# Early-fusion attention on one core: VectorE's program reordered within an image, row tiles merged in scaling and residual adds

## The chip, the cores and the metric

The kernel runs on one core of one Trainium2 chip. The metric is the device time of one execution in microseconds; the time before is the median of three runs. TensorE (PE) does the matrix products and transposes, VectorE (DVE) and ScalarE (ACT) the elementwise work, GpSimd (POOL) elementwise work and indirect transfers, SyncE (SP) issues transfers. The engines run their own instruction streams and wait for each other on semaphores.

## The reference, cut to what matters

Sixteen images become 196 patch tokens each, 128 text tokens of width 192 are appended, and one attention block and one mixture-of-experts block follow, both with a layer norm ahead and a residual behind:

```python
h = _L0_tok_ref(x, gamma, beta, W, b)            # (16, 196, 192)
h = jnp.concatenate([h, txt], axis=1)            # (16, 324, 192)
h = h + _L0_attn_ref(_layernorm(h), basis_w, core, head_residual, value_w, value_b)
h = h + _L0_ffn_ref(_layernorm(h), router_w, w1, w2)

# attention, 12 heads of width 16, rank 64
latent = einsum('bnh,rh->bnr', hidden, basis_w)
scores = einsum('bnr,hrs,bms->bhnm', latent, head_mats, latent) / 8
probs = softmax(scores)
v = einsum('bnh,oh->bno', hidden, value_w) + value_b
ctx = einsum('bhnm,bhmd->bhnd', probs, v)
```

The expert block routes each token to its best two of eight experts; its layer norm, routing and the sorting of rows by expert are done inside the attention stage, image by image.

## The kernel before, in words

Four stages follow each other: `tokenize`, `attention`, `experts` and `combine`. The change lies in `attention` alone.

An image has 324 rows, kept as three row tiles: two of 98 patch rows and one of 128 text rows (`TILE_ROWS`). The 12 heads are treated in three groups of four. For each engine there is a program that is written out by hand: `body(i, p, ...)` is one image and loops over `h`, the 12 heads; `run` calls it for images 0 to 3, then in a hardware loop over pairs up to image 13, then for 14 and 15. The flags say what a body does beside the attention of image `i`: `front` prepares queries, values and row maxima of image i+1, `prep` the layer norm of image i+2, `post` finishes image i-1, `place` routes image i-2, `send` scatters the rows of image i-3. Body 14 has no `prep`, body 15 neither `prep` nor `front`. The order of an engine's work within a head is the order of the `if` lines in its `body`.

TensorE in each head: the query product of image i+1 (L1427, L1428), the scores of image i by key (L1464, L1465), and one or two "pairs" of image i+1's scores by query (L1440, two chunks of 128 rows into the one buffer `ps_s`). VectorE takes the maximum over each pair (`maximum`, L1164), and the next pair waits for it. VectorE also makes the low half of each query (`query`, q_lo, L1158), which the next head's query product waits for. Groups of products (L1486) come in heads 4, 8 and the next body's head 0; ScalarE copies them out, TensorE transposes them into `ps_m` (`turn_products`, L1495), VectorE divides by the sums (`sums_inverse` L1173, `scale_products` L1183), GpSimd adds them to `h_back` (`residual_add`, L912).

The values of image i+1 are made in `ps_m` too: TensorE's `value` (L1417) in heads 3, 5 and 6, VectorE's `value` (L1154) adds the bias and moves them out, part 0 in head 4, part 1 in head 7. `ps_m` is shared, so in TensorE's head 7 the transposes of group 0 wait for part 1:

```python
if h == 7:
    if front:
        pe.wait_ge(v_ready, 2 * (i + 2))
    elif post:
        pe.wait_ge(scaled_ready, 2 * GROUPS * i)
    turn_products(i, 0)
```

The norm pieces on VectorE: `layernorm_stats` (L1103, image i+2), `layernorm` (L1138, writes `xn`, which TensorE transposes in head 9, L1404), `post_stats` (L1190), `post_refine`, `post_norm` (L1204, writes `routed`). Each of them does three row tiles. `picks_step` (L1220 to L1245) is the routing in 15 small chained steps over heads 3 to 6, `sum_inverse` (L1251, L1253) its sum, which GpSimd's `places_of` waits for. GpSimd's body is: `residual_add` of group 1, `keep_latents`, `scatter` (six indirect transfers, L892), `residual_add` of group 2, `residual_add` of group 0, `places_of`.

Of the kernel before, what the change touches and what calls it, by code (L numbers as in the profile page):

```python
# [9 lines left out]
ALU = mybir.AluOpType  # L10
# [515 lines left out]

RANK_COL, LOGIT_COL = 400, 448
# [28 lines left out]
def attention(nc, txt, basis_w, core, head_residual, value_w, value_b, router_w, h_dram, h2_dram, rows_dram, kept,  # L556
# [9 lines left out]
    with ExitStack() as ctx:  # L566
# [146 lines left out]
        PARTS = [(0, 2, PTILE), (2, 3, TEXT)]  # L713
# [27 lines left out]
        def _(sp):  # L741
# [47 lines left out]
            def store(i, p):  # L789

                sp.wait_ge(h2_ready, 2 * GROUPS * (i + 1))
# [17 lines left out]
        def _(pool):  # L809
# [94 lines left out]
            def residual_add(i, p, g):  # L904

                if g == 0:
                    pool.wait_ge(back_in[p], of_pair(i, p, 32))
                pool.wait_ge(scaled_ready, 2 * (GROUPS * i + g + 1))
                pool.nop(nofuse=True)
                for a, b, rows in PARTS:  # L910
                    at = h_back[0:rows, p, a:b, g * GROUP * HEAD_DIM:(g + 1) * GROUP * HEAD_DIM]
                    pool.tensor_tensor(at, at, scaled[0:rows, (GROUPS * p + g) % 2, a:b, :, :].rearrange("p t b e -> p t (b e)"),  # L912
                                       ALU.add).then_inc(h2_ready, 1)
# [180 lines left out]
        def _(dve):  # L1094
# [5 lines left out]
            def layernorm_stats(i, p):  # L1100
                dve.wait_ge(front_in[p], of_pair(i, p, 32))
                for t in range(NTILES):
# [65 lines left out]
            def sums_inverse(i, g):  # L1168
# [3 lines left out]
                for a, b, rows in PARTS:  # L1172
                    dve.reciprocal(recip[0:rows, a:b, :, :], src[0:rows, a:b, :, HEAD_DIM:HEAD_DIM + 1]).then_inc(recip_ready, 1)  # L1173

            def scale_products(i, p, g):

                n = GROUPS * i + g
                if not isinstance(n, int) or n >= 2:
                    dve.wait_ge(h2_ready, 2 * n - 2)
                dve.wait_ge(recip_ready, 2 * n + 2)  # L1180
                src = ps_m[:, 0, 0:NTILES * GROUP * 32].rearrange("p (t b e) -> p t b e", t=NTILES, b=GROUP)
                for a, b, rows in PARTS:
                    dve.tensor_tensor(scaled[0:rows, (GROUPS * p + g) % 2, a:b, :, :], src[0:rows, a:b, :, 0:HEAD_DIM],  # L1183
                                      recip[0:rows, a:b, :, :].to_broadcast([rows, b - a, GROUP, HEAD_DIM]),
                                      ALU.mult).then_inc(scaled_ready, 1)

            def post_stats(i, p):
                dve.wait_ge(h2_ready, 2 * GROUPS * (i + 1))
                for t in range(NTILES):
# [8 lines left out]
            def post_norm(i, p):  # L1198
                dve.wait_ge(refined2, 4 * i + 4)
                if not isinstance(i, int) or i >= 2:  # L1200

                    dve.wait_ge(scattered[p], of_pair(i - 2, p, 16 * TOPK * NTILES))
                for t in range(NTILES):
# [106 lines left out]
            def body(i, p, front, prep, post, place, send):  # L1310
                for h in range(HEADS):
# [6 lines left out]
                    if prep and h == LATENTS_AT + 1:  # L1318
                        latents(i + 2, p, ps_m[:, 1, :])
                    if post and h == 0:  # L1320
                        maximum(i, p, LAST_PAIRS[0])
                        if place:
                            post_norm(i - 2, p)
                        maximum(i, p, LAST_PAIRS[1])
                    if prep and h in (4, 5):
                        layernorm_refine(i + 2, 2 * (h - 4))
                    if front and h in PAIRS_BEFORE:
                        maximum(i + 1, 1 - p, PAIRS_BEFORE[h])
                    if prep and h == 2:
                        layernorm_stats(i + 2, p)  # L1330
                    if h == 8:
                        sums_inverse(i, 0)
                    if post and h in (9, 10):
                        post_refine(i - 1, 2 * (h - 9))
                    if post and h == 7:
                        post_stats(i - 1, 1 - p)
# [20 lines left out]
                    if post and h == 7:  # L1357
                        post_moments(i - 1)
                    if post and h in (9, 10):
                        post_refine(i - 1, 2 * (h - 9) + 1)  # L1360
                    if place and h == 8:
                        sum_inverse(i - 2)

            def epilogue():
                post_norm(IMAGES - 2, 0)
# [18 lines left out]
        def _(pe):  # L1384
# [164 lines left out]
            def body(i, p, front, prep, post, place, send):  # L1549
# [4 lines left out]
                for h in range(HEADS):  # L1554
# [13 lines left out]
                    if place and h == POST_TURN:  # L1568
                        pe.wait_ge(scaled_ready, 2 * (GROUPS * i - 1))
# [4 lines left out]
                    if front and h in VALUE_SLOT:  # L1574
                        if h == 3:
                            pe.wait_ge(max_rows_ready, 3 * i + 3)
                        if post and h == 5:
                            pe.wait_ge(scaled_ready, 2 * GROUPS * i)
# [3 lines left out]
                    if post and h == 2:  # L1582
                        if place:
                            pe.wait_ge(x2T_ready, i - 1)
                        else:
                            pe.wait_ge(scaled_ready, 2 * (GROUPS * i - 1))
# [8 lines left out]
                    if h == 7:  # L1595
                        if front:
                            pe.wait_ge(v_ready, 2 * (i + 2))
                        elif post:
                            pe.wait_ge(scaled_ready, 2 * GROUPS * i)
# [3 lines left out]
                    if prep and h == TURN_AT:  # L1603
                        pe.wait_ge(scaled_ready, 2 * (GROUPS * i + 1))
# [4 lines left out]
                    if h == 11:  # L1609
                        pe.wait_ge(scaled_ready, 2 * (GROUPS * i + 1))  # L1610
                        turn_products(i, 1)

            def epilogue():
                products(IMAGES - 1, 1, 2, False)
                pe.wait_ge(scaled_ready, 2 * (GROUPS * IMAGES - 1))
                turn_products(IMAGES - 1, 2)
                for i in range(IMAGES - 2, IMAGES):

                    pe.wait_ge(scaled_ready, 2 * GROUPS * IMAGES)
# [599 lines left out]
```

## Time and profile before

| what | value |
|---|---|
| median of 3 runs | 1326.12 us (1324.88 to 1328.04) |
| profiled execution, its own time | 1325.78 us |
| its span | 1324.1 us |
| mean granted TensorE clock | 0.899 |
| busy: TensorE, VectorE, ScalarE, GpSimd | 79%, 62%, 46%, 27% |
| attention, from the first image's head 7 to the last transposes | 283 to 849 us of the span |

The page gives each engine's busy share over the whole span. "Idle before, releaser" is the time an engine stood still just before an instruction, and who ended it. A clock of 1.00 is TensorE at its full rate. Line numbers are those of the kernel before.

### The profile page before, as it was taken

What the parts mean: (1) busy time and instruction counts of PE and PEld (TensorE: products, weight loads), DVE (VectorE), ACT (ScalarE), POOL (GpSimd) and SP (SyncE); (2) the same over time, 40 slices, a digit from 0 to 9 for tenths busy, and PEclk for the clock granted to TensorE, in tenths of its full rate; (3) what the DMA queues carried; (4) which work ended last, traced back from release to release, by engine and by line L of the source; (5) the groups of instructions that cost most, each with busy time, mean ns of one, the idle gap of its engine ahead of it and who ended that gap; (6) DMA issues with size and microseconds to landing.
All of it is one profiled execution on the core that took longest, in us unless ns stands there. A gap on an engine that the chain in (4) does not pass through costs nothing. (4 is left out here: it accounts for less than half of the span.)

```text
span 1324.1 us, 26709 instructions
## 1 busy us (share of the span) xinstructions
PE 1046.5 (79%) x7564; PEld 880.2 (66%) x7565; DVE 825.0 (62%) x2280; ACT 614.7 (46%) x1273; POOL 360.7 (27%) x705
## 2 busy tenths in 40 slices
PE   1659883799999999999999999716999999999400
PEld 1559882577777777777787777515878888788300
DVE  3569996567677676777777776417445444445355
ACT  0157871256566565555665665405344444444100
POOL 2112212000133332233333333552222222222322
PEclk9878996599899998999999999857899999999755
DMA  8450005000011110111111000106111111111187
GB/s 189 87 157 18 21 20 161 1 9 17 24 40 32 39 32 23 31 38 38 38 30 38 28 25 21 52 31 164 52 55 56 54 56 56 52 57 39 43 228 218
DMA packets 79461, 78.40 MB, mean 59 GB/s; under 512 B 11583, under 2 KB 70260, under 8 KB 79408
## 3 DMA queue, kind: packets, MB, share of 16 engines
q1 hardware_dynamic: 60494, 51.04, 14.8%
q0 software_dynamic: 11008, 20.76, 5.1%
q10 hardware_dynamic: 7906, 5.94, 1.8%
q8 instruction: 28, 0.46, 0.2%
q14 instruction: 25, 0.20, 0.1%
HBM read 49.53 MB, written 28.51 MB: 59 GB/s over the span
## 5 line engine op out<-in xcount | busy, mean ns | idle before, releaser
L1164 DVE TENSOR_REDUCE row_max<-ps_s 128x2 f32<-128x648 f32 x248 | 200.3, 808 | 80.2 <-PE ps_s L1440 76.5
L999 ACT ACTIVATE probs<-ps_t 108x512 f32<-108x512 f32 (+1 forms) x384 | 201.7, 575 | 21.2 <-PE ps_t L1465 13.7
L1464 PE MATMUL ps_t<-q_lo,lat_one 128*108 128x324 f32 (+2 forms) x768 | 198.1, 294 | 3.4 <-DMA q_lo<-max_rows 1.9
L1465 PE MATMUL ps_t<-q_hi,lat_t 128*108 128x324 f32 (+2 forms) x768 | 192.3, 291 | 0.0
L1774 POOL DMA_INDIRECT results<-result,goal_int x88 | 86.6, 984 | 248.1 <-DVE result L1915 221.3
L1158 DVE TENSOR_TENSOR q_lo<-ps_q,q_hi 64x324 fp32r<-64x324 f32 x192 | 92.9, 484 | 85.2 <-ACT q_hi L991 84.9
L912 POOL TENSOR_TENSOR h_back<-h_back,scaled 98x128 f32<-98x128 f32 x96 | 35.3, 388 | 403.4 <-DVE scaled L1183 266.9
L1464 PEld LDWEIGHTS ps_t<-q_lo,lat_one 128*108 128x108 f32 x768 | 137.9, 180 | 7.2 <-issue 4.6
L1465 PEld LDWEIGHTS ps_t<-q_hi,lat_t 128*108 128x108 f32 x768 | 138.2, 180 | 0.0
L1440 PE MATMUL ps_s<-lat_q,q_hi 128*128 128x324 f32 x481 | 128.8, 347 | 7.5 <-DVE row_max L1164 7.5
L991 ACT ACTIVATE q_hi<-ps_q 128x324 fp32r<-128x324 f32 x192 | 84.4, 440 | 102.9 <-PE ps_q L1428 99.6
L2008 PE MATMUL ps_y<-w_both,hT_hi 128*128 x352 | 114.6, 381 | 5.7 <-issue 3.7
L1440 PEld LDWEIGHTS ps_s<-lat_q,q_hi 128*128 128x128 f32 x481 | 82.6, 196 | 38.6 <-issue 31.5
L1828 ACT ACTIVATE hT_hi<-ps_tB 128x512 fp32r<-128x512 f32 x88 | 52.5, 597 | 107.7 <-PE ps_tB L1995 107.7
L892 POOL DMA_INDIRECT rows_by_expert<-routed,place_int x96 | 94.3, 983 | 28.9 <-issue 26.8
L1898 DVE TENSOR_TENSOR x_lo<-ps_x,x_hi 96x256 fp32r<-96x256 f32 x88 | 37.0, 421 | 88.3 <-ACT x_hi L1820 88.3
L1486 PE MATMUL ps_v<-probs,values 108*32 108x324 f32 x1152 | 91.6, 453 | 0.4 <-ACT probs L999 0.4
L486 PE MATMUL psO<-w_hi,winT_lo 108*112 108x192 f32 x252 | 70.8, 281 | 24.7 <-DVE winT_lo L390 24.7
L1910 DVE TENSOR_TENSOR hT_lo<-ps_tB,hT_hi 128x512 fp32r<-128x512 f32 x88 | 60.9, 692 | 45.4 <-ACT hT_hi L1828 45.4
L1824 ACT ACTIVATE hidden<-ps_h 128x512 f32<-128x512 f32 x88 | 52.6, 598 | 78.2 <-PE ps_h L1987 78.2
L2009 PE MATMUL ps_y<-w_both,hT_lo 128*128 x352 | 88.8, 252 | 0.0
L2008 PEld LDWEIGHTS ps_y<-w_both,hT_hi 128*128 128x128 f32 x352 | 66.5, 189 | 26.9 <-issue 26.8
(267 smaller groups left out, 2418.8 us busy)
## 6 DMA issues: line engine op xcount, KB each, us to landing
lines<-in_x SPq DMA_DIRECT2D x8, 1176.0 KB
rows<-rows_by_expert SPq DMA_DIRECT2D x88, 96.5 KB, 1.9
part<-results SPq DMA_DIRECT2D x32, 147.0 KB
w_raw<-in_L_ffn_w SPq DMA_DIRECT2D x1, 3072.0 KB, 13.5
w_raw<-in_L_ffn_w SPq DMA_DIRECT2D x2, 1536.0 KB, 13.4
part<-results SPq DMA_DIRECT2D x16, 192.0 KB
h<-tok SPq DMA_DIRECT2D x28, 84.0 KB
h_front<-h SPq DMA_DIRECT2D x16, 147.0 KB
```

Of the source, the lines that this page charges most:

```text
L892: pool.indirect_dma_start(rows_dram[:, :], bass.IndirectOffsetOnAxis(place_int[0:rows, p, t, k:k + 1], 0), routed[0:rows, p, k, t, :], Non ...
L991: act.activation(q_hi[:, p, head(h)], ps_q[:, 0:N], ACT.Copy).then_inc(q_hi_ready, 1)
L999: act.activation(probs[:, slot, a:b], ps_t[0:KEYS, a:b], ACT.Exp, scale=SCORE_SCALE).then_inc(probs_ready, 1)
L1158: dve.tensor_tensor(q_lo[0:RANK, p, head(h)], ps_q[0:RANK, 0:N], q_hi[0:RANK, p, head(h)].bitcast(F32), ALU.subtract).then_inc(q_lo_ready, 1)
L1164: dve.tensor_reduce(row_max[:, p, 2 * j:2 * j + chunks], src[:, :].rearrange("p (c m) -> p c m", c=2)[:, 0:chunks, 0:N], AX, ALU.max).then ...
L1440: mm = pe.matmul(dst[:, r * BANK:r * BANK + N], q_hi[:, p, at:at + 128], lat_q[:, p, :], start=True, stop=True)
L1464: pe.matmul(ps_t[0:KEYS, a:b], lat_one[:, p, keys], q_lo[:, p, queries], start=True, stop=False)
L1465: mm = pe.matmul(ps_t[0:KEYS, a:b], lat_t[:, p, keys], q_hi[:, p, queries], start=False, stop=True)
L1486: mm = pe.matmul(ps_v[32 * b:32 * (b + 1), 0:N], values[:, p, c, g * GROUP + b, :], probs[:, slot * GROUP + b, c * N:(c + 1) * N], start=( ...
L1774: pool.indirect_dma_start(results_dram[:, :], bass.IndirectOffsetOnAxis(goal_int[:, u, :], 0), result[:, u, :], None, bounds_check=RESULTS ...
L2008: pe.matmul(ps_y[:, v, 0:2 * DIM], hT_hi[:, v, at], both, start=(c == 0), stop=False)
L2009: mm = pe.matmul(ps_y[:, v, 0:DIM], hT_lo[:, v, at], hi, start=False, stop=(c == INNER - 1))
```

## The change

It does five things, all in `attention`:

- VectorE's `value` of part 1 moves in head 7 from the end of the head to right behind q_lo.
- `post_stats` moves from head 7, ahead of the maximum, to the ends of heads 5 (one row tile) and 6 (two); `layernorm` from heads 5, 6, 7 to 6, 7, 8; `layernorm_stats` from head 2 to heads 1 (two tiles) and 2.
- `post_norm` moves from head 0 (image i-2, between the two last maxima) to heads 10 and 11 of the body before (image i-1); the call in the epilogue falls away. `sum_inverse` moves from head 8 to head 9.
- `sums_inverse`, `scale_products` and `residual_add` take all three row tiles in one instruction of 128 rows each, where two stood (98 rows of two tiles, 128 of one). So the transposes write 128 rows for every tile; rows 98 to 127 of the patch tiles hold sums that are never read out.
- The semaphores `recip_ready`, `scaled_ready` and `h2_ready` count one per group, not two.

```diff
+STATS_SLOT = {1: (0, 1), 2: (2,)}
+NORM_SLOT = {6: 0, 7: 1, 8: 2}
+POST_STATS_SLOT = {5: (0,), 6: (1, 2)}
+POST_NORM_SLOT = {10: (0,), 11: (1, 2)}
...
@@ residual_add
-                pool.wait_ge(scaled_ready, 2 * (GROUPS * i + g + 1))
+                pool.wait_ge(scaled_ready, GROUPS * i + g + 1)
                 pool.nop(nofuse=True)
-                for a, b, rows in PARTS:
-                    at = h_back[0:rows, p, a:b, g * GROUP * HEAD_DIM:(g + 1) * GROUP * HEAD_DIM]
...
+                at = h_back[:, p, :, g * GROUP * HEAD_DIM:(g + 1) * GROUP * HEAD_DIM]
+                pool.tensor_tensor(at, at, scaled[:, (GROUPS * p + g) % 2, :, :, :].rearrange("p t b e -> p t (b e)"),
+                                   ALU.add).then_inc(h2_ready, 1)
...
@@ sums_inverse, scale_products
-                for a, b, rows in PARTS:
-                    dve.reciprocal(recip[0:rows, a:b, :, :], src[0:rows, a:b, :, HEAD_DIM:HEAD_DIM + 1]).then_inc(recip_ready, 1)
+                dve.reciprocal(recip[:, :, :, :], src[:, :, :, HEAD_DIM:HEAD_DIM + 1]).then_inc(recip_ready, 1)
...
-                for a, b, rows in PARTS:
-                    dve.tensor_tensor(scaled[0:rows, (GROUPS * p + g) % 2, a:b, :, :], src[0:rows, a:b, :, 0:HEAD_DIM],
...
+                dve.tensor_tensor(scaled[:, (GROUPS * p + g) % 2, :, :, :], src[:, :, :, 0:HEAD_DIM],
+                                  recip[:, :, :, :].to_broadcast([128, NTILES, GROUP, HEAD_DIM]),
+                                  ALU.mult).then_inc(scaled_ready, 1)
...
+            def post_stats(i, p, tiles=range(NTILES)):
+                if 0 in tiles:
+                    dve.wait_ge(h2_ready, GROUPS * (i + 1))
+                for t in tiles:
                     dve.bn_stats(stats2[:, t, :], h_back[:, p, t, :]).then_inc(dve_ln2, 1)
...
@@ VectorE's body
+                    if front and h == 7:
+                        value(i + 1, 1 - p, 1)
                     if post and h == 0:
                         maximum(i, p, LAST_PAIRS[0])
-                        if place:
-                            post_norm(i - 2, p)
                         maximum(i, p, LAST_PAIRS[1])
...
-                    if post and h == 7:
-                        post_stats(i - 1, 1 - p)
...
-                    if prep and h in (5, 6, 7):
-                        layernorm(i + 2, p, h - 5)
+                    if post and h in POST_STATS_SLOT:
+                        post_stats(i - 1, 1 - p, POST_STATS_SLOT[h])
+                    if post and h == 7:
+                        post_moments(i - 1)
+                    if prep and h in NORM_SLOT:
+                        layernorm(i + 2, p, NORM_SLOT[h])
...
-                    if front and h == 7:
-                        value(i + 1, 1 - p, 1)
...
+                    if post and h in POST_NORM_SLOT:
+                        post_norm(i - 1, 1 - p, POST_NORM_SLOT[h])
-                    if place and h == 8:
+                    if place and h == 9:
                         sum_inverse(i - 2)
...
@@ TensorE, turn_products
-                for t, (at, rows) in enumerate(zip(TILE_AT, TILE_ROWS)):
-                    mm = pe.transpose(ps_m[0:rows, 0, t * GROUP * 32:(t + 1) * GROUP * 32], ctx_sb[:, at:at + rows], ident[:, :])
+                for t, at in enumerate(TILE_AT):
+                    mm = pe.transpose(ps_m[:, 0, t * GROUP * 32:(t + 1) * GROUP * 32], ctx_sb[:, at:at + 128], ident[:, :])
```

Three places of VectorE's program show how the order moves (the first body of the hardware loop; register instructions are left out).

Heads 6 and 7 on VectorE, before, from the first routing step behind head 6's maximum; `stats` from `h_back` are the post-statistics, `values` the value additions:

```order
L1243 TENSOR_TENSOR key<-pick 128x24 [waits route]
L1138 TENSOR_SCALAR xn<-h_front,moments,newton 128x192
L1245 TENSOR_TENSOR picked<-key,valid 128x24 [waits route]
L1158 TENSOR_TENSOR q_lo<-ps_q,q_hi 64x324 [waits q_hi_ready]
L1190 BN_STATS stats<-h_back 128x6 [waits h2_ready]
L1190 BN_STATS stats<-h_back 128x6 x2
L1164 TENSOR_REDUCE row_max<-ps_s 128x2 [waits s_mm]
L1138 TENSOR_SCALAR xn<-h_front,moments,newton 128x192
L1154 TENSOR_TENSOR values<-ps_m,value_bias 108x24x16 [waits v_mm]
L1196 BN_AGGR moments<-stats 128x2 [waits dve_ln2]
```

The same place with the change:

```order
L1247 TENSOR_TENSOR key<-pick 128x24 [waits route]
L1193 BN_STATS stats<-h_back 128x6 x2
L1142 TENSOR_SCALAR xn<-h_front,moments,newton 128x192 [waits refined]
L1249 TENSOR_TENSOR picked<-key,valid 128x24 [waits route]
L1162 TENSOR_TENSOR q_lo<-ps_q,q_hi 64x324 [waits q_hi_ready]
L1158 TENSOR_TENSOR values<-ps_m,value_bias 108x24x16 [waits v_mm]
L1168 TENSOR_REDUCE row_max<-ps_s 128x2 [waits s_mm]
L1199 BN_AGGR moments<-stats 128x2 [waits dve_ln2]
L1142 TENSOR_SCALAR xn<-h_front,moments,newton 128x192
```

The values now stand right behind q_lo and ahead of the maximum; two statistics tiles stand ahead of q_lo instead.

Head 8 and the start of head 9 on VectorE, before:

```order
L1164 TENSOR_REDUCE row_max<-ps_s 128x2 [waits s_mm]
L1173 RECIPROCAL recip<-ps_m 98x8 [waits ctx_turned]
L1173 RECIPROCAL recip<-ps_m 128x4
L1164 TENSOR_REDUCE row_max<-ps_s 128x2 [waits s_mm]
L1183 TENSOR_TENSOR scaled<-ps_m,recip 98x128 [waits recip_ready]
L1183 TENSOR_TENSOR scaled<-ps_m,recip 128x64
L1251 TENSOR_REDUCE sums<-expo 128x3 [waits expo_ready]
L1253 RECIPROCAL summed<-sums 128x3 [waits sums_ready]
L1158 TENSOR_TENSOR q_lo<-ps_q,q_hi 64x324 [waits q_hi_ready]
```

The same place with the change:

```order
L1168 TENSOR_REDUCE row_max<-ps_s 128x2 [waits s_mm]
L1176 RECIPROCAL recip<-ps_m 128x12 [waits ctx_turned]
L1185 TENSOR_TENSOR scaled<-ps_m,recip 128x192 [waits recip_ready,h2_ready]
L1142 TENSOR_SCALAR xn<-h_front,moments,newton 128x192
L1162 TENSOR_TENSOR q_lo<-ps_q,q_hi 64x324 [waits q_hi_ready]
```

One reciprocal and one scaling stand where two stood, a norm tile follows them, and the two routing sums are gone to head 9 (a second maximum stands between reciprocal and scaling here too).

The end of a body and the start of the next on VectorE, before, from head 11's q_lo; `routed` is the post-norm:

```order
L1158 TENSOR_TENSOR q_lo<-ps_q,q_hi 64x324 [waits q_hi_ready]
L1143 TENSOR_TENSOR lat_q<-ps_m,lat_q 64x324 [waits lat_hi]
L1164 TENSOR_REDUCE row_max<-ps_s 128x2 [waits s_mm]
L1183 TENSOR_TENSOR scaled<-ps_m,recip 128x64
L1204 TENSOR_SCALAR routed<-h_back,moments,newton 128x192 [waits scattered1,refined2]
L1204 TENSOR_SCALAR routed<-h_back,moments,newton 128x192 x2
L1164 TENSOR_REDUCE row_max<-ps_s 128x1 [waits s_mm]
```

The same place with the change, from the last refining step of head 10:

```order
L1128 TENSOR_TENSOR newton<-rstd,newton 128x3 [waits refined2]
L1208 TENSOR_SCALAR routed<-h_back,moments,newton 128x192 [waits scattered1]
L1162 TENSOR_TENSOR q_lo<-ps_q,q_hi 64x324 [waits q_hi_ready]
L1147 TENSOR_TENSOR lat_q<-ps_m,lat_q 64x324 [waits lat_hi]
L1168 TENSOR_REDUCE row_max<-ps_s 128x2 [waits s_mm]
L1208 TENSOR_SCALAR routed<-h_back,moments,newton 128x192 x2
L1162 TENSOR_TENSOR q_lo<-ps_q,q_hi 64x324 [waits q_hi_ready]
```

The three post-norm tiles have left the place between head 0's maxima; one stands at the end of head 10, two at the end of head 11, ahead of head 0's q_lo.

## Rows read from the trace of the kernel before

**Rows 1.** The page: busy time, share of the span and instructions of TensorE and VectorE.

```profile
PE 1046.5 (79%) x7564; PEld 880.2 (66%) x7565; DVE 825.0 (62%) x2280; ACT 614.7 (46%) x1273; POOL 360.7 (27%) x705
```

**Rows 2.** Waits of TensorE in attention (225 to 862): total us, times, longest us.

```profile
PE ps_m L1495 <- DVE values L1154: 34.5, 15, 2.4
PE ps_s L1440 <- DVE row_max L1164: 7.5, 16, 1.0
```

**Rows 3.** Timeline of TensorE, head 7 of five bodies: start, duration, [idle before, releaser].

```profile
282.97 0.53 PE L1495 MATMUL ps_m<-identA,ctx_sb 128*98 128x128 f32 x3 [1.68 <-DVE values L1154]
...
317.68 0.53 PE L1495 MATMUL ps_m<-identA,ctx_sb 128*98 128x128 f32 x3 [2.21 <-DVE values L1154]
...
621.14 0.47 PE L1440 MATMUL ps_s<-lat_q,q_hi 128*128 128x324 f32 x2
623.99 0.54 PE L1495 MATMUL ps_m<-identA,ctx_sb 128*98 128x128 f32 x3 [2.39 <-DVE values L1154]
...
810.58 0.53 PE L1495 MATMUL ps_m<-identA,ctx_sb 128*98 128x128 f32 x3 [1.94 <-DVE values L1154]
```

**Rows 4.** Windows: length, busy time of each engine, granted clock, DMA share, GB/s.

```profile
282.97:317.68 34.71, 31.48 (x257) 26.21 (x258) 23.92 (x61) 20.85 (x46) 3.00 (x8) 1.00 0.06 18
317.68:353.90 36.22, 33.37 (x276) 28.08 (x276) 27.35 (x86) 21.95 (x50) 3.10 (x8) 1.00 0.08 22
353.90:774.32 420.42, 389.32 (x3125) 323.43 (x3125) 304.06 (x948) 249.65 (x572) 138.01 (x341) 0.96 0.11 33
470.70:507.56 36.86, 34.05 (x285) 28.33 (x285) 27.66 (x88) 22.59 (x52) 12.51 (x31) 1.00 0.12 35
507.56:547.28 39.72, 36.90 (x285) 30.25 (x285) 27.60 (x88) 22.73 (x52) 12.54 (x31) 0.92 0.11 32
660.89:699.18 38.29, 35.46 (x284) 29.75 (x284) 27.62 (x88) 22.75 (x52) 12.51 (x31) 0.96 0.11 33
810.58:849.30 38.72, 35.91 (x322) 27.21 (x323) 18.19 (x73) 23.82 (x54) 16.70 (x50) 0.96 0.09 27
```

**Rows 5.** Timeline of VectorE, heads 5 to 7 of one body.

```profile
618.69 0.38 DVE L1138 TENSOR_SCALAR xn<-h_front,moments,newton 128x192 f32<-128x192 f32 x1
...
621.19 0.48 DVE L1158 TENSOR_TENSOR q_lo<-ps_q,q_hi 64x324 fp32r<-64x324 f32 x1
621.59 0.86 DVE L1190 BATCH_NORM_STATS2 stats<-h_back 128x6 f32<-128x192 f32 x3
622.38 0.81 DVE L1164 TENSOR_REDUCE row_max<-ps_s 128x2 f32<-128x648 f32 x1
623.11 0.36 DVE L1138 TENSOR_SCALAR xn<-h_front,moments,newton 128x192 f32<-128x192 f32 x1
623.40 0.54 DVE L1154 TENSOR_TENSOR values<-ps_m,value_bias 108x384 f32<-108x384 f32 x1
```

**Rows 6.** Timeline of VectorE and TensorE around head 9's transposes of xn.

```profile
629.46 0.41 DVE L1183 TENSOR_TENSOR scaled<-ps_m,recip 98x128 f32<-98x128 f32 x2
...
630.21 0.73 PE L1404 MATMUL ps_m<-identA,xn 98*96 98x98 f32 x6
```

**Rows 7.** Groups by form, VectorE, attention: count | busy us, mean ns of one | idle before.

```profile
L1204 DVE TENSOR_SCALAR routed<-h_back,moments,newton 128x192 f32<-128x192 f32 x48 | 18.8, 446 | 2.4 <-DMA rows_by_expert<-routed,place_int 2.4
...
L1183 DVE TENSOR_TENSOR scaled<-ps_m,recip 128x64 f32<-128x64 f32 x48 | 10.3, 215 | 0.0
```

**Rows 8.** Timeline of VectorE and TensorE, head 0 of a body.

```profile
600.02 0.49 DVE L1158 TENSOR_TENSOR q_lo<-ps_q,q_hi 64x324 fp32r<-64x324 f32 x1 [0.34 <-ACT q_hi L991]
...
601.04 0.82 DVE L1164 TENSOR_REDUCE row_max<-ps_s 128x2 f32<-128x648 f32 x1
...
602.49 0.42 PE L1440 MATMUL ps_s<-lat_q,q_hi 128*128 128x324 f32 x1
```

**Rows 9.** Timeline of GpSimd: the last of six scatters, and the addition of group 2.

```profile
609.53 0.97 POOL L892 DMA_INDIRECT rows_by_expert<-routed,place_int  x1 [0.31 <-issue]
611.48 0.73 POOL L912 TENSOR_TENSOR h_back<-h_back,scaled 98x128 f32<-98x128 f32 x2 [0.99 <-DVE scaled L1183]
```

More of the change, by code:

```diff
@@ L710, in head @@
             return slice(h * N, (h + 1) * N)
-        PARTS = [(0, 2, PTILE), (2, 3, TEXT)]
         VALUE_PARTS = [(2, 3), (0, 2)]
@@ L1099, in _, with layernorm_stats @@
             dve.memset(q_hi[:, :, FLAT:].bitcast(F32), 0.0).then_inc(one_row, 1)
-            def layernorm_stats(i, p):
-                dve.wait_ge(front_in[p], of_pair(i, p, 32))
-                for t in range(NTILES):
+            def layernorm_stats(i, p, tiles=range(NTILES)):
+                if 0 in tiles:
+                    dve.wait_ge(front_in[p], of_pair(i, p, 32))
+                for t in tiles:
                     dve.bn_stats(stats[:, t, :], h_front[:, p, t, :]).then_inc(dve_ln, 1)
@@ L1178, in scale_products @@
                 if not isinstance(n, int) or n >= 2:
-                    dve.wait_ge(h2_ready, 2 * n - 2)
-                dve.wait_ge(recip_ready, 2 * n + 2)
+                    dve.wait_ge(h2_ready, n - 1)
+                dve.wait_ge(recip_ready, n + 1)
                 src = ps_m[:, 0, 0:NTILES * GROUP * 32].rearrange("p (t b e) -> p t b e", t=NTILES, b=GROUP)
-                for a, b, rows in PARTS:
-                    dve.tensor_tensor(scaled[0:rows, (GROUPS * p + g) % 2, a:b, :, :], src[0:rows, a:b, :, 0:HEAD_DIM],
[L1184 to L1189, printed above, removed]
+                dve.tensor_tensor(scaled[:, (GROUPS * p + g) % 2, :, :, :], src[:, :, :, 0:HEAD_DIM],
+                                  recip[:, :, :, :].to_broadcast([128, NTILES, GROUP, HEAD_DIM]),
+                                  ALU.mult).then_inc(scaled_ready, 1)
+            def post_stats(i, p, tiles=range(NTILES)):
+                if 0 in tiles:
+                    dve.wait_ge(h2_ready, GROUPS * (i + 1))
+                for t in tiles:
                     dve.bn_stats(stats2[:, t, :], h_back[:, p, t, :]).then_inc(dve_ln2, 1)
@@ L1196, in post_moments, with post_norm @@
                     dve.bn_aggr(moments2[:, t, :], stats2[:, t, :]).then_inc(dve_ln2, 1)
[L1198 to L1203, printed above, removed]
+            def post_norm(i, p, tiles=range(NTILES)):
+                if 0 in tiles:
+                    dve.wait_ge(refined2, 4 * i + 4)
+                    if not isinstance(i, int) or i >= 2:
+                        dve.wait_ge(scattered[p], of_pair(i - 2, p, 16 * TOPK * NTILES))
+                for t in tiles:
                     dve.tensor_scalar(routed[:, p, 0, t, 0:DIM], h_back[:, p, t, :], moments2[:, t, 0:1], newton2[:, 2, t:t + 1],
@@ L1326, in body @@
                         layernorm_refine(i + 2, 2 * (h - 4))
+                    if post and h in (9, 10):
+                        post_refine(i - 1, 2 * (h - 9))
                     if front and h in PAIRS_BEFORE:
                         maximum(i + 1, 1 - p, PAIRS_BEFORE[h])
-                    if prep and h == 2:
-                        layernorm_stats(i + 2, p)
+                    if prep and h in STATS_SLOT:
+                        layernorm_stats(i + 2, p, STATS_SLOT[h])
                     if h == 8:
                         sums_inverse(i, 0)
-                    if post and h in (9, 10):
-                        post_refine(i - 1, 2 * (h - 9))
-                    if post and h == 7:
-                        post_stats(i - 1, 1 - p)
                     for n in picking[:len(picking) // 2]:
@@ L1609, in body @@
                     if h == 11:
-                        pe.wait_ge(scaled_ready, 2 * (GROUPS * i + 1))
+                        pe.wait_ge(scaled_ready, GROUPS * i + 1)
                         turn_products(i, 1)
```

21 lines of the change are left out of this document (8 added, 13 removed).

## The prediction

> **What bounds the kernel now.** Start with the page's busy times: TensorE is busy 79% of the span, VectorE 62% [rows 1]. That is a mean over stages, so go on to the waits of TensorE inside the attention stage. One entry dominates: the transposes of the products (L1495) wait for VectorE's value additions (L1154), 34.5 us in 15 waits; the next one, score pairs behind row maxima, is 7.5 us in 16 [rows 2]. Fifteen is once per body with a next image (bodies 0 to 14). The timelines show the size of single waits: 1.68 us in body 0, 2.21 in body 1, 2.39 in body 2 and in the eleven after it, 1.94 in body 14 [rows 3]. All sit in head 7.
>
> Now take windows from one such transpose to the next, that is one image each [rows 4]. They show two things. An image takes 36.86 us when the granted clock is 1.00, 38.29 at a mean of 0.96 and 39.72 at 0.92. So the clock costs 1.4 us in some images and 2.9 in others. The clock has two levels (1.00 is 2.4 GHz, 0.50 is 1.2 GHz), and every fall in this stretch comes within a few us after a head-7 stall. Not every stall is followed by one: the images after the 1.68 and the 2.21 us stalls stay at 1.00, and of the twelve after a 2.39 us stall four are like the 36.86 us row, six like the 38.29 and two like the 39.72 one. In the same windows VectorE is busy 27.6 of 36.9 us: it has room over an image, but not in head 7.
>
> Why it is late there is in VectorE's timeline of one clean image [rows 5]. TensorE ends its pair 8 at 621.14 + 0.47 = 621.61 and then has nothing until the values are added. VectorE's order in head 7 is q_lo (starts 621.19), three statistics tiles (621.59), the maximum of pair 8 (622.38), a norm tile (623.11), and only then the values (623.40, 0.54 long). TensorE goes on at 623.99, 0.05 after their end. The maximum cannot start before TensorE's pair 8 ends, so the values stand behind TensorE's own work too.
>
> **The change part by part.**
>
> *1. Value additions first, statistics to heads 5 and 6.* Starts are used here, since VectorE's instructions overlap at their ends [rows 5]. Taken from between q_lo and the values: statistics 622.38 - 621.59 = 0.79 us, maximum 0.73, norm tile 0.29, together 1.81. Given back: in head 6 two of the three statistics tiles now stand ahead of q_lo (2/3 of 0.79 = 0.53); the norm tile of head 6 stays one norm tile, and in head 5 a statistics tile (0.26) takes the place of a norm tile (0.29). No row here has idle time ahead of it, so the 0.53 us push the values back in full. Net 1.81 - 0.53 = 1.28 us per body: the values end about 622.66, and 1.1 us of the 2.39 remain. Body 14 has no norm tile to lose: 0.79 + 0.73 - 0.53 = 0.99. Sum: 14 x 1.28 + 0.99 = **18.9 us**. Lower bound: all three statistics tiles are paid (1.81 - 0.79 = 1.02; 14 x 1.02 + 0.73 = 15.0). Upper: idle gaps that I don't see take them all (14 x 1.81 + 1.52 = 26.9). I take the middle one, since the timeline shows VectorE back to back. What is late next is the same addition, now 1.1 us behind pair 8; the maximum of pair 8 slips to about 623.4, but its reader, pair 9, comes in head 8, behind transposes, ranks, a query product and six or more score products.
>
> *2. The clock.* If the stall shrinks to 1.1 us I expect the falls after it to go. Their price by rows [rows 4]: eleven images from 353.90 to 774.32 take 420.42 us, and eleven clean ones would take 11 x 36.86 = 405.5, so 14.9; after body 14 the mean of 0.96 is again one fall, 1.4 as in the 38.29 us image. Sum **16.3 us**, bounds 0 (all falls stay) and 16.3. I take the upper end, because the rows nearest to a 1.1 us stall are the 1.68 and 2.21 us ones, and after both the clock stayed. The Trainium skill ("TensorE: Matmul & The Clock Gate", Terms) prices a lowered clock as the time spent at it times the share of pulses held back: by the means, 8% of 420.42 and of 38.72 us lie at half clock, 36.7 us, so an estimated 18.4 us and a sum 2.1 us lower. The rows price it less, since part of the work at the lower clock does not wait for columns, and the rows are taken.
>
> *3. Norm tiles one head later (heads 6 to 8).* The last one now stands behind head 8's scaling, and the transposes of head 9 (L1404) need it. Now the scaling starts at 629.46 and the transposes at 630.21, right behind TensorE's pair 11 [rows 6]. The merged scaling takes between 0.29 us (its larger half alone) and 0.41 (both), less the overlap, then a norm tile of 0.37: it ends 630.0 to 630.2. Nothing lost, or up to 0.1 us. Taken: 0. The pair of reductions for the routing sum moves from head 8 to the end of head 9, so GpSimd's routing chain starts some 2 us later; it is not waited for before the next body.
>
> *4. Post-norm tiles from head 0 to heads 10 and 11.* Three tiles of 446 ns [rows 7]. Two at the end of head 11 make q_lo of the next head 0 late: 0.8 us less the 0.34 it idles now [rows 8], about 0.5. That head's first maximum would end near 602.3 in place of 601.86, still before TensorE wants it at 602.49, because the products of group 2 lie between. In return the second maximum has no norm ahead of it, but it waits for TensorE anyway. Both 0: the products cover them. If that cover went (0.2 us left), each further 0.1 us would cost 1.4 us in all. The input of the norm (GpSimd's last addition) and the scatter that frees its buffer lie a half body earlier.
>
> *5. Statistics of the next image in heads 1 and 2, merged row tiles.* The first fall into idle time behind head 1's first maximum. Merging takes away 48 small scalings (215 ns) [rows 7], as many reciprocals, and the smaller of the two GpSimd additions that take 0.73 us together [rows 9]; inside the loop the results go to GpSimd, which has idled 0.99 us there [rows 9]. At the end of attention they are on the path once: scaling, addition and the scatters follow each other. Bounds 0 and 0.7 (0.2 for the scaling, half of 0.73 for the addition, 0.1 for the reciprocal); taken 0.4, since the longer instruction eats part. The transposes now load 128 columns for all tiles; they are loads of the same form as the third, at nothing that would show.
>
> Sum: 18.9 + 16.3 + 0.4 = 35.6 us. The profiled execution took 1325.8 us (span 1324.1), 0.3 under the median of 1326.12: forecast **1290.5 us**.
>
> **Rivals.**
>
> *The clock keeps falling.* The stall shrinks, but TensorE still pauses 1.1 us ahead of short transposes in every image, and the falls remain. For it: eight of the twelve 2.39 us stalls were followed by one, so the level is easily lost. Against: body 0 and body 1. Time: 1325.8 - 18.9 - 0.4 = 1306.5. The Trainium skill ("TensorE: Matmul & The Clock Gate", A second HAM failure mode) speaks for this one: it reports that brief idling between groups of matmuls, if it comes often, is enough to swing the clock between its levels. Whether one such pause per image is often enough no run here shows.
>
> *The stall shrinks by the full 1.81 us*, the moved statistics being hidden: 1325.8 - 26.9 - 16.3 - 0.4 = 1282. Against it stands the gapless VectorE of rows 5.
>
> *The norm tile of head 8 is late*, and head 9's transposes wait. If the merged scaling took 0.6 us, 0.3 us in 14 bodies: 4 us, 1294.7.
>
> *Slower: VectorE blocks on GpSimd in head 5.* The first post-statistics tile now waits in head 5 for GpSimd's addition of group 2, and q_lo, the maxima and the values of heads 6 and 7 queue behind it. GpSimd ends that addition at 611.48 + 0.73 = 612.2 [rows 9]; the slot, where a norm tile stands now, comes at 618.69 [rows 5]: 6.5 us to spare. GpSimd's order is addition, casts, six scatters at 0.97 + 0.31 = 1.3 us each [rows 9], addition. If the later routing chain (2 us) delayed the scatters, and they waited once for a full set (7.8 us), VectorE would be 3.3 us late in 13 bodies: 43 us less the 19.3 of parts 1 and 5, so 1349 with the clock as now. It decides from 6.5 + 1.3 us of lateness on. Nothing in the profile shows GpSimd that late in the loop.
>
> **Numbers.** Forecast as written 0.62 (its own range 1285 to 1297); clock keeps falling 0.13; full 1.81 us 0.08; late norm tile 0.12; slower 0.03; no change, because another wait of the same size in head 7 takes over, 0.02. The range 1282 to 1304 leaves out most of the clock rival, the slower one and no change: under 0.2. The sign: faster by over 0.2% (about what a measurement of this kernel can tell) 0.95, within it 0.02, slower 0.03.
>
> **What would show it.** Right: the waits of L1495's successor for the values fall to about 15 x 1.1 us; images take 35.6 us at a granted clock of 1.00; no new releaser of TensorE above 5 us. Part 1 is wrong if the remaining stall is near 0.6 or near 2; part 2 if windows of one image still show 0.96 or 0.92; part 3 if the transposes of xn wait for VectorE; part 4 if head 0's second pair waits for the first's maximum; part 5's cover if VectorE waits for h_back in head 5. The whole would be wrong if images took 36.9 us or more at full clock.

## The result and the profile after

The changed kernel takes a median of 1291.94 us (four runs, 1287.65 to 1293.12) where the kernel before took 1325.75 (four runs, 1324.88 to 1328.04): a ratio of 0.9737, 95% interval 0.9711 to 0.9762. The profiled execution took 1291.7 us, with a span of 1290.0.

The line numbers have moved by 3 or 4: the transposes of the products are L1498 now, the value additions L1158, the maxima L1168. The page's busy times:

```profile
PE 1034.7 (80%) x7564; PEld 869.9 (67%) x7565; DVE 816.9 (63%) x2184; ACT 614.0 (48%) x1273; POOL 353.7 (27%) x657
```

VectorE's 96 and GpSimd's 48 missing instructions are the merged ones. TensorE does the same 7564 matmuls in 11.8 us less busy time than in [rows 1], at a mean granted clock of 0.906 where it was 0.899.

Waits of TensorE in attention (225 to 830): total us, times, longest.

```profile
PE ps_m L1498 <- DVE values L1158: 15.4, 15, 1.1
PE ps_s L1443 <- DVE row_max L1168: 7.5, 16, 1.0
```

The wait for the values fell from 34.5 to 15.4 us, the one for the maxima stayed at 7.5 [rows 2]. TensorE's timeline shows its size in bodies 0, 1, 9 and 14, against [rows 3]:

```profile
284.32 0.55 PE L1498 MATMUL ps_m<-identA,ctx_sb 128*128 128x128 f32 x3 [0.40 <-DVE values L1158]
...
318.05 0.55 PE L1498 MATMUL ps_m<-identA,ctx_sb 128*128 128x128 f32 x3 [0.92 <-DVE values L1158]
...
600.79 0.45 PE L1443 MATMUL ps_s<-lat_q,q_hi 128*128 128x324 f32 x2
602.36 0.55 PE L1498 MATMUL ps_m<-identA,ctx_sb 128*128 128x128 f32 x3 [1.11 <-DVE values L1158]
...
779.84 0.55 PE L1498 MATMUL ps_m<-identA,ctx_sb 128*128 128x128 f32 x3 [0.81 <-DVE values L1158]
```

Windows between such transposes (length, busy time of each engine, granted clock, DMA share, GB/s), against [rows 4]: the same eleven images, one of them, and the stretch after body 14.

```profile
353.28:744.65 391.37, 374.27 (x3125) 312.33 (x3125) 298.56 (x881) 249.03 (x572) 132.98 (x308) 1.00 0.12 36
424.55:460.08 35.53, 34.00 (x285) 28.40 (x285) 27.14 (x81) 22.63 (x52) 12.05 (x28) 1.00 0.12 37
779.84:817.06 37.22, 34.76 (x323) 26.01 (x323) 17.93 (x64) 23.52 (x54) 16.27 (x45) 1.00 0.10 29
```

No window of one image shows a clock below 1.00 any more. Eleven images went from 420.42 to 391.37 us, 35.58 each; the single clean image from 36.86 to 35.53.

VectorE's timeline of heads 6 and 7, as in [rows 5]:

```profile
600.45 0.62 DVE L1193 BATCH_NORM_STATS2 stats<-h_back 128x6 f32<-128x192 f32 x2
600.98 0.36 DVE L1142 TENSOR_SCALAR xn<-h_front,moments,newton 128x192 f32<-128x192 f32 x1
...
601.36 0.48 DVE L1162 TENSOR_TENSOR q_lo<-ps_q,q_hi 64x324 fp32r<-64x324 f32 x1
601.76 0.54 DVE L1158 TENSOR_TENSOR values<-ps_m,value_bias 108x384 f32<-108x384 f32 x1
602.22 0.81 DVE L1168 TENSOR_REDUCE row_max<-ps_s 128x2 f32<-128x648 f32 x1
```

TensorE's pair 8 is done at 601.24. The values now start 0.40 us behind q_lo, ahead of the maximum. What holds them is q_lo, which starts late by the two statistics tiles: 600.98 - 600.45 = 0.53 us.

Where the span's 34.1 us went, in us:

| stretch | before | after | difference |
|---|---|---|---|
| start to the first head-7 transposes | 282.97 | 284.32 | +1.35 |
| from there to the last head-7 transposes | 566.33 | 532.74 | -33.59 |
| from there to the experts | 45.84 | 45.53 | -0.31 |
| experts and combine | 428.96 | 427.41 | -1.55 |

### The profile page after: what moved, and what is told of

It is laid out like the page before. It is cut to its first block and busy times, and to the rows that moved or that the text cites. A ratio compares the mean times of both kernels' runs of the same rounds, so it can differ in the third digit from the quotient of the medians.

```text
span 1290.0 us, 26520 instructions
## 1 busy us (share of the span) xinstructions
PE 1034.7 (80%) x7564; PEld 869.9 (67%) x7565; DVE 816.9 (63%) x2184; ACT 614.0 (48%) x1273; POOL 353.7 (27%) x657
## 3 DMA queue, kind: packets, MB, share of 16 engines
q1 hardware_dynamic: 60494, 51.04, 14.9%
## 5 line engine op out<-in xcount | busy, mean ns | idle before, releaser
L1168 DVE TENSOR_REDUCE row_max<-ps_s 128x2 f32<-128x648 f32 x248 | 200.8, 810 | 76.1 <-PE ps_s L1443 71.8
L1467 PE MATMUL ps_t<-q_lo,lat_one 128*108 128x324 f32 (+2 forms) x768 | 192.5, 288 | 3.3 <-DMA q_lo<-max_rows 1.9
L1468 PE MATMUL ps_t<-q_hi,lat_t 128*108 128x324 f32 (+2 forms) x768 | 187.5, 286 | 0.0
L1467 PEld LDWEIGHTS ps_t<-q_lo,lat_one 128*108 128x108 f32 x768 | 134.0, 174 | 7.0 <-issue 4.1
L1468 PEld LDWEIGHTS ps_t<-q_hi,lat_t 128*108 128x108 f32 x768 | 134.4, 175 | 0.0
L1443 PE MATMUL ps_s<-lat_q,q_hi 128*128 128x324 f32 x481 | 128.1, 346 | 7.5 <-DVE row_max L1168 7.5
L915 POOL TENSOR_TENSOR h_back<-h_back,scaled 128x192 f32<-128x192 f32 x48 | 28.6, 595 | 357.1 <-DVE scaled L1185 230.9
L1443 PEld LDWEIGHTS ps_s<-lat_q,q_hi 128*128 128x128 f32 x481 | 81.5, 194 | 38.7 <-issue 26.6
L1489 PE MATMUL ps_v<-probs,values 108*32 108x324 f32 x1152 | 88.5, 440 | 0.4 <-ACT probs L1002 0.4
```

Source lines behind the costliest of these rows:

```text
L1168: dve.tensor_reduce(row_max[:, p, 2 * j:2 * j + chunks], src[:, :].rearrange("p (c m) -> p c m", c=2)[:, 0:chunks, 0:N], AX, ALU.max).then ...
L1443: mm = pe.matmul(dst[:, r * BANK:r * BANK + N], q_hi[:, p, at:at + 128], lat_q[:, p, :], start=True, stop=True)
L1467: pe.matmul(ps_t[0:KEYS, a:b], lat_one[:, p, keys], q_lo[:, p, queries], start=True, stop=False)
L1468: mm = pe.matmul(ps_t[0:KEYS, a:b], lat_t[:, p, keys], q_hi[:, p, queries], start=False, stop=True)
L1489: mm = pe.matmul(ps_v[32 * b:32 * (b + 1), 0:N], values[:, p, c, g * GROUP + b, :], probs[:, slot * GROUP + b, c * N:(c + 1) * N], start=( ...
```

## The experiments

The theory is that of the prediction: the pause ahead of the head-7 transposes is paid once as time and, where it is long, a second time as a fall of the clock. Rivals: the merged tiles or the other moves carry part of the gain, and the clock depends on something else that was changed. All are timed in interleaved runs; the kernel before took 1326.96, 1328.12 and 1327.44 us in the three rounds, and each ratio is to the kernel before of its own round. "Pause" is TensorE's wait for the values in bodies 2 to 13, "falls" the images of the eleven in the middle whose clock is below 1.00.

| kernel | us | ratio (95%) | pause | eleven images | falls |
|---|---|---|---|---|---|
| before [rows 2 to 4] | 1325.75 | 1 | 2.39 | 420.42 | 8 |
| change | 1291.94 | 0.9737 (0.9711 to 0.9762) | 1.11 | 391.37 | 0 |
| e1, before with the values first | 1283.71 | 0.9685 (0.9658 to 0.9713) | 0.58 | 385.76 | 0 |
| e2, change with the values last | 1322.39 | 0.9966 (0.9941 to 0.9991) | 2.32 | 413.81 | 6 |
| e3, change, values behind the maximum | 1316.67 | 0.9934 (0.9909 to 0.996) | 1.84 | 411.67 | 8 |
| e4, change, statistics in head 7 | 1284.22 | 0.969 (0.9664 to 0.9716) | 0.58 | 385.59 | 0 |
| e6, before with merged tiles | 1328.21 | 1.0002 (0.9978 to 1.0026) | 2.39 | 420.24 | 8 |
| e7, change without merging | 1292.16 | 0.9726 (0.9682 to 0.9769) | 1.11 | 392.36 | 0 |
| e8, e3 and e4 together | 1296.32 | 0.9754 (0.9704 to 0.9804) | 1.39 | 394.63 | 0 |
| e9, before, values in head 6 | 1278.48 | 0.9622 (0.958 to 0.9665) | none | 382.25 | 0 |
| e5, e4 with values in head 6 | 1277.59 | 0.962 (0.9575 to 0.9666) | none | 379.16 | 0 |

**e1: the kernel before, with the value additions of head 7 moved and nothing else.**

```diff
                         latents(i + 2, p, ps_m[:, 1, :])
+                    if front and h == 7:
+                        value(i + 1, 1 - p, 1)
                     if post and h == 0:
...
-                    if front and h == 7:
-                        value(i + 1, 1 - p, 1)
```

> The kernel before with one move alone: the value additions of head 7 right behind q_lo; statistics, norms and two-part instructions stay. Theory (VectorE's order in head 7 sets the wait): the wait falls from 2.39 by the full 1.81 us to about 0.6 us per body, since no statistics tile moves ahead of q_lo; the clock stays up; 1325.8 - 26.9 - 16.3 = about 1283 us, under the changed kernel. Rival (the moved norm pieces or the merged tiles carry a good part of the gain): 1300 us or more.

Its wait in attention, and its eleven images:

```profile
PE ps_m L1495 <- DVE values L1154: 8.2, 15, 0.6
```

```profile
348.06:733.82 385.76, 374.52 (x3124) 311.96 (x3125) 302.71 (x947) 249.10 (x572) 137.94 (x341) 1.00 0.13 37
```

One of the five things that the change does gives more than the whole: 8.2 us less than the change's 1291.94, which was timed in another round. The wait is 8.2 against 15.4 us, which accounts for 7.2 of it.

**e2: the change, with the values back at the end of head 7.**

```diff
-                    if front and h == 7:
-                        value(i + 1, 1 - p, 1)
...
                         picks_step(i - 2, n)
+                    if front and h == 7:
+                        value(i + 1, 1 - p, 1)
```

> The changed kernel with the value additions put back at the end of head 7; everything else of the change stays. Theory: statistics gone from head 7 (-0.79), two tiles ahead of q_lo (+0.53), the moments now ahead of the values (+0.29): the wait is 2.4 us again, the clock falls after most of them again, 1322 to 1328 us. Rival (other parts carry the gain): 1310 us or less.

```profile
PE ps_m L1498 <- DVE values L1158: 33.5, 15, 2.3
```

The wait is 33.5 us in total, the falls are back, and the time is 30 us above the change: what the rest of the change gives is no more than the 0.3% that remain. In the traces the eleven images are 6.6 us shorter than before, of which the pauses explain 11 x 0.07 = 0.8; the rest is the clock, since six images fell here, and eight before, two of them at twice the price [rows 4].

**e3: the change, with the values behind head 7's maximum.**

```diff
                         maximum(i + 1, 1 - p, PAIRS_AFTER[h])
+                    if front and h == 7:
+                        value(i + 1, 1 - p, 1)
```

(The line ahead of head 0's maxima is gone, as in e2.)

> The changed kernel with the value additions behind head 7's maximum, ahead of moments and norm. The wait should be 1.10 + 0.73 = 1.83 us, 10 us in 14 bodies: 1302 us at full clock. It asks how long the pause must be for the clock to fall. If the length decides (8 of 12 pauses of 2.39 us had a fall, none of 12 of 1.10 us): falls in some of the images, 1302 to 1314 us. Rival (anything under 2 us is safe, as after body 0's 1.68 us): no fall, 1302 us, every image at a granted clock of 1.00.

Windows of the eleven images, of one without and one with a fall:

```profile
355.43:767.10 411.67, 386.43 (x3125) 322.64 (x3125) 298.57 (x882) 250.09 (x572) 133.03 (x308) 0.97 0.12 34
579.56:615.85 36.29, 34.02 (x284) 28.38 (x285) 27.15 (x82) 22.66 (x52) 12.08 (x28) 1.00 0.11 33
615.85:653.78 37.93, 35.67 (x285) 29.49 (x285) 27.14 (x82) 22.73 (x52) 12.06 (x28) 0.96 0.12 35
```

The two images differ by 1.64 us at the same pause, and by 35.67 - 34.02 = 1.65 in TensorE's busy time: the fall is paid in busy time alone. The time lies above the expected range. The clock fell in eight images where the range had left room for fewer, and the reading that a pause of 1.84 us leaves the clock alone is out.

**e4: the change, with all post-statistics in head 7 again.**

```diff
-POST_STATS_SLOT = {5: (0,), 6: (1, 2)}
+POST_STATS_SLOT = {7: (0, 1, 2)}
```

> The changed kernel with the three post-statistics tiles back in head 7, behind values and maximum, in place of heads 5 and 6. Theory (the two tiles ahead of q_lo cost 0.53 us per body): the wait is 0.6 us, an image takes 35.05 us, 14 x 0.53 = 7.4 us less than the changed kernel: about 1284 us. Rival (the statistics had to leave head 7, or else moments and head 8's q_lo come late): images of 35.4 us or more, 1289 us or more.

```profile
351.51:737.10 385.59, 374.26 (x3125) 312.19 (x3125) 298.87 (x881) 249.15 (x572) 133.11 (x308) 1.00 0.12 37
```

```profile
PE ps_m L1498 <- DVE values L1158: 8.2, 15, 0.6
```

The pause is 0.58, so the move of the statistics costs 1.11 - 0.58 = 0.53 us per body, the two tiles counted above; with it undone the change is 7.7 us faster and equals e1. The norm, post-norm and merging parts, which e4 has and e1 has not, come to nothing that can be measured.

**e6: the kernel before with the merged tiles alone. e7: the change with two instructions again where it merged.** The order of VectorE's body is that of the kernel before in e6, that of the change in e7.

```diff
 e6
-                for a, b, rows in PARTS:
-                    dve.reciprocal(recip[0:rows, a:b, :, :], ...
+                dve.reciprocal(recip[:, :, :, :], ...
 e7
-                dve.reciprocal(recip[:, :, :, :], ...
+                for a, b, rows in PARTS:
+                    dve.reciprocal(recip[0:rows, a:b, :, :], ...
...
```

> The merged row tiles alone, with VectorE's order as before. Theory (nobody in the loop waits for scaling or addition): the wait for the values stays at 2.39 us, the time within 1 us of before apart from where the clock falls, 1321 to 1328 us. Rival (merging carries part of the gain): under 1318 us.

> The reordering alone, with two instructions for scaling, reciprocal and addition as before. Theory: as the changed kernel, 1290 to 1294 us, images of 35.6 us at full clock. Rival (merging is needed for it): 1296 us or more, by a wait of head 9's transposes for the norm tile behind the longer scaling.

Their waits for the values, in e6 and in e7:

```profile
PE ps_m L1499 <- DVE values L1158: 34.5, 15, 2.4
```

```profile
PE ps_m L1502 <- DVE values L1160: 15.3, 15, 1.1
```

They are those of the kernel before and of the change, and so are their times. The reordering is the whole gain, the merging none that these runs can tell from zero.

**e8: e3's order with e4's statistics, so that the values stand where they stand in e3 and the pause is shorter.**

```diff
-POST_STATS_SLOT = {5: (0,), 6: (1, 2)}
+POST_STATS_SLOT = {7: (0, 1, 2)}
...
                         maximum(i + 1, 1 - p, PAIRS_AFTER[h])
+                    if front and h == 7:
+                        value(i + 1, 1 - p, 1)
```

> As the kernel with the post-statistics back in head 7, but the value additions behind head 7's maximum: a pause of 0.58 + 0.73 = 1.31 us per image, between the 1.10 us that had no fall of the clock in 12 images and the 1.84 us that had them in most. If the clock holds: 14 x 0.73 = 10 us more than with 0.58 us, 1294 us, all images at 1.00 and 35.8 us. If it falls as after 1.84 us: some images at 0.95 and 37.3 us, up to 1310 us.

```profile
PE ps_m L1498 <- DVE values L1158: 20.8, 15, 1.4
```

```profile
356.17:750.80 394.63, 374.37 (x3125) 312.24 (x3125) 301.42 (x881) 249.06 (x572) 133.02 (x308) 1.00 0.12 35
```

With the values behind the maximum, as in e3, but a pause of 1.39 in place of 1.84 us, no image falls. So it isn't the place of the additions as such: the two kernels differ in where the statistics stand, and in the pause through that. Nor is it the place of the statistics alone: the kernel before has them in head 7 as e8 has, and falls; the change has them in heads 5 and 6 as e3 has, and does not. The pause is 0.08 us longer than expected, the time 2.3 us above the 1294.

**e9: the kernel before, with the values in head 6 behind that head's maximum. e5: the same on top of e4.**

```diff
                         maximum(i + 1, 1 - p, PAIRS_AFTER[h])
+                    if front and h == 6:
+                        value(i + 1, 1 - p, 1)
...
-                    if front and h == 7:
-                        value(i + 1, 1 - p, 1)
```

> The kernel before with one move alone: the value additions from the end of head 7 to head 6, right behind that head's maximum. TensorE writes these values ahead of that pair, so they are ready, and nothing of head 7 lies ahead of them any more. Theory (TensorE is the bound once this wait is gone): no wait for the values, images of 34.5 us, 14 x 0.58 = 8 us less than with the values behind head 7's q_lo: about 1275 us. Rival (another wait takes its place, since q_lo and the maximum of head 7 now come 0.5 us later): images of 35 us, 1283 us or more.

> All of the change, but with the value additions in head 6 behind its maximum and the post-statistics in head 7. Theory (beyond the place of the value additions and the statistics, nothing in the change moves the time): as the kernel before with that one line moved, 1276 to 1281 us, images of 34.7 us. Rival (with the wait gone, the norms' new heads or the merged tiles pay after all): under 1274 us.

The eleven images of e9:

```profile
350.64:732.89 382.25, 377.19 (x3126) 312.71 (x3124) 301.62 (x947) 248.91 (x574) 138.03 (x341) 1.00 0.13 37
```

and of e5:

```profile
353.17:732.33 379.16, 374.06 (x3126) 312.96 (x3125) 298.82 (x881) 249.12 (x574) 132.98 (x308) 1.00 0.13 37
```

The wait for the values is gone in both, and both beat the kernel before and the change: they are the best versions here. Their intervals overlap almost entirely. e5 lies in its expected range, so its rival (under 1274 us) is out. e9 came 3.5 us above what was expected, and its images 0.25 us above 34.5; against e5 that is 377.19 - 374.06 = 3.1 us of TensorE's busy time at the same clock. Grouped by line, only the score pairs (L1440, L1443 in e5) differ by more than 0.2 us, 90.9 against 89.9; where the rest lies stays open. One two-line move in the kernel before is thus worth more (3.8%) than the whole change (2.6%).

## Why the prediction was right, point by point

1290.5 was forecast and 1291.94 came; the profiled executions differ by 34.1 us against 35.6.

**Part 1 (18.9 forecast, 19.1 measured).** The pauses came out as its working has them: 0.40 in body 0 (1.68 - 1.28), 0.92 in body 1 (2.21 - 1.28 = 0.93), 1.11 in bodies 2 to 13. The choice between its bounds is tested by e1 and e4: without the two tiles ahead of q_lo the pause shrinks by 2.39 - 0.58 = 1.81, the number of its upper bound (the waits of e1 fall by 26.3 us in all, 0.6 less than that bound, mostly because body 0's 1.68 us were less than 1.81), and the tiles give 0.53 back. So the rival with the full 1.81 us failed for the reason given, that VectorE is gapless there. Only body 14 was off, 0.81 where 0.95 was expected.

**Part 2 (16.3 forecast).** The eleven images became shorter by 420.42 - 391.37 = 29.05 us. The pauses take 11 x 1.28 = 14.1 of it, and the rows' price of the falls, 14.9, makes that 29.0. The stretch after body 14 went from 38.72 to 37.22: 1.5 where 1.4 was forecast. The Trainium skill ("TensorE: Matmul & The Clock Gate", Terms) would price the falls of these eleven images, by the mean of 0.96, at an estimated 0.04 x 420.42 = 16.8 us, and the sum would be 30.9: the measured 29.05 stands with the rows. (The mean is rounded, but windows of 0.2 us give 33.9 us at half clock in these images, and so 16.9 by the same rule.)

**The rival of a falling clock.** With pauses of 1.11 us no image fell, nor with 1.39 (e8). With 1.84 us the clock fell in eight of eleven images (e3), with 2.32 in six (e2). The forecast's reason was bodies 0 and 1, whose 1.68 and 2.21 us left the clock alone; e3 shows that this was a weaker reason than it looked, since 1.84 us in the loop does not. The forecast held because 1.11 is also below 1.39, which no row of before could show: to that extent the 16.3 us of part 2 came out by luck. The prediction's reading that every fall comes within a few us after a stall is also loose: by windows of 0.5 us, the falls of the kernel before begin between 0.3 us before the stall's end and 1.0 us after it. The Trainium skill ("TensorE: Matmul & The Clock Gate", A second HAM failure mode) has frequent brief idling swing the clock; for one pause per image of 1.39 us or less no run here bears that out, with 1.84 us (e3) the clock did swing, and for more frequent pauses no run shows it either way.

**Part 3 (0).** VectorE and TensorE around head 9's transposes of xn, against [rows 6]:

```profile
607.83 0.35 DVE L1185 TENSOR_TENSOR scaled<-ps_m,recip 128x192 f32<-128x192 f32 x1
...
608.10 0.37 DVE L1142 TENSOR_SCALAR xn<-h_front,moments,newton 128x192 f32<-128x192 f32 x1
608.15 0.45 PE L1443 MATMUL ps_s<-lat_q,q_hi 128*128 128x324 f32 x2
...
608.52 0.76 PE L1407 MATMUL ps_m<-identA,xn 98*96 98x98 f32 x6
608.52 0.51 PEld L1407 LDWEIGHTS ps_m<-identA,xn 98*96 98x96 f32 x6 [0.18 <-DVE xn L1142]
```

The weight loads of these transposes in the kernel before:

```profile
630.18 0.51 PEld L1404 LDWEIGHTS ps_m<-identA,xn 98*96 98x96 f32 x6 [0.21 <-issue]
```

The merged scaling takes 0.35 us, inside the bounds of 0.29 and 0.41. The norm tile ends at 608.47, and the weight loads of the transposes wait 0.18 us for it, as in ten bodies (1.8 us in all). So what the prediction named as a sign against part 3, transposes of xn that wait for VectorE, is there. It costs nothing: before, the loads stood idle 0.21 us at this place without waiting for a norm tile, the transposes follow the start of TensorE's pair 11 by 0.37 us here (608.52 - 608.15) and by 0.43 before, and the images have the length that the pauses and the clock give. But no cover is left: any later, and the rival of a late norm tile would have begun to cost.

**Part 4 (0).** The end of a body and head 0 on VectorE, with TensorE's next pair, against [rows 8]:

```profile
614.89 0.67 DVE L1208 TENSOR_SCALAR routed<-h_back,moments,newton 128x192 f32<-128x192 f32 x2
615.48 0.48 DVE L1162 TENSOR_TENSOR q_lo<-ps_q,q_hi 64x324 fp32r<-64x324 f32 x1
...
616.47 0.82 DVE L1168 TENSOR_REDUCE row_max<-ps_s 128x2 f32<-128x648 f32 x1
617.77 0.41 PE L1443 MATMUL ps_s<-lat_q,q_hi 128*128 128x324 f32 x1
```

The maximum ends at 617.29 and TensorE's next pair starts at 617.77, with no wait for it: 0.48 us of cover, where 0.2 was forecast.

**Part 5 (0.4).** The stretch behind the last transposes is 0.31 us shorter. e6 and e7 show nothing measurable elsewhere.

**The slower rival.** GpSimd's last scatter, its addition of group 2 and VectorE's first statistics tile, against [rows 9]:

```profile
589.20 0.97 POOL L896 DMA_INDIRECT rows_by_expert<-routed,place_int  x1 [0.31 <-issue]
591.12 0.59 POOL L915 TENSOR_TENSOR h_back<-h_back,scaled 128x192 f32<-128x192 f32 x1 [0.95 <-DVE scaled L1185]
...
598.32 0.35 DVE L1193 BATCH_NORM_STATS2 stats<-h_back 128x6 f32<-128x192 f32 x1
```

The addition ends at 591.71; head 5's first statistics tile starts at 598.32. It has 6.6 us to spare, where 6.5 were read from before, and VectorE does not wait for it in the loop. The rival's wait does come once, in body 15, which prepares no image and so reaches head 5 sooner; VectorE's timeline there:

```profile
801.60 0.36 DVE L1193 BATCH_NORM_STATS2 stats<-h_back 128x6 f32<-128x192 f32 x1 [1.61 <-POOL h_back L915]
```

Behind it stand no q_lo, no maxima and no values of a next image, and TensorE's waits in heads 5 to 9 of that body are those of before: it costs nothing there.

**What was not in the sum.** The start is 2.6 us longer beside body 0's 1.28 us gain: from 200 us to the first transposes of head 7 TensorE's granted clock was 0.60 and it was busy 54.78 us in the changed kernel, where it was 0.69 and 50.69 before. The experts took 1.55 us less. Neither was followed further; together they are a loss of 1.1 us, most of the gap to the forecast. The start varies by more than that between the kernels run here: those transposes come at 280.73 us in e1, at 284.24 in e6, which has the order of the kernel before, and at 286.43 in e8.

## What to carry to other kernels

On an engine that is not the bottleneck, order the work inside a head by who waits for it: what the bound engine needs at once goes ahead of what only has to be done by the end of the body, and what reads a shared buffer should not stand behind work that itself waits for the bound engine. Then ask how early its inputs are there; one head earlier took the whole wait away (e9), while moving two statistics tiles ahead of them cost 7.7 us of the possible gain (e4). Price a pause of TensorE by its length and by the clock rows of the images after it, and look whether it can be brought below the lengths after which they show falls.

## What was not expected of the hardware

Short pauses, one per image, left the clock alone: in the change, e1, e4, e7 and e8, none of the 75 pauses (0.39 to 1.39 us, fifteen in each) was followed by a fall. With longer ones it fell after some and not after others: in eight of eleven images with 2.39 us (the kernel before, and e6) and with 1.84 (e3), in six with 2.32 (e2). The shortest pause before a fall is that of body 14 in e3, 1.55 us; in body 1 of e2 a fall followed 2.15 us. The pause and the window behind it in e3:

```profile
803.00 0.55 PE L1498 MATMUL ps_m<-identA,ctx_sb 128*128 128x128 f32 x3 [1.55 <-DVE values L1158]
```

```profile
803.00:841.89 38.89, 36.40 (x323) 26.74 (x323) 17.20 (x63) 23.67 (x54) 16.28 (x45) 0.96 0.09 27
```

and in e2:

```profile
319.09 0.55 PE L1498 MATMUL ps_m<-identA,ctx_sb 128*128 128x128 f32 x3 [2.15 <-DVE values L1158]
```

```profile
319.09:357.14 38.05, 35.15 (x275) 28.58 (x276) 26.85 (x78) 22.02 (x50) 2.59 (x5) 0.96 0.07 21
```

So above 1.39 us the length alone does not decide: 1.65 us in body 1 of e3, and 1.68 and 2.21 in bodies 0 and 1 of the kernel before, were followed by no fall. Whether the moment at which a pause comes matters, which no run varies by itself, and why the longer pause of e2 shows fewer falls than e3's, stays open.

Merging two instructions gave little on VectorE even in their own time. Groups by form in attention of the changed kernel (count, busy us, mean ns of one, idle before):

```profile
L915 POOL TENSOR_TENSOR h_back<-h_back,scaled 128x192 f32<-128x192 f32 x48 | 28.6, 595 | 357.1 <-DVE scaled L1185 230.9 <-issue 125.9 <-POOL place_int L887 0.4
...
L1185 DVE TENSOR_TENSOR scaled<-ps_m,recip 128x192 f32<-128x192 f32 x48 | 17.0, 355 | 3.4
...
L1176 DVE RECIPROCAL recip<-ps_m 128x12 f32<-128x12 f32 x48 | 10.5, 218 | 9.9 <-PE ps_m L1498 9.9
```

GpSimd's addition takes 595 ns where the two took 0.73 us [rows 9], and the scaling 355 ns where the two took 0.41 us [rows 6]: of the 215 ns of the small one [rows 7] only some 55 are saved, since the two already overlapped.
